# A new order of the work in a banded attention and feed-forward block on one core

### What does this kernel compute?

```python
def _layernorm(x, eps=1e-05): ...                  # no weight, no bias
def attn(x, W_qkv, b_qkv, ln_w, ln_b):             # x: 4 x 1024 x 128
    q, k, v = split(x @ W_qkv + b_qkv)
    scores = einsum('bid,bjd->bij', q, k) / sqrt(128 * 32)
    scores = scores * band_mask(T, 32)             # i - 32 < j <= i, no softmax
    return layer_norm(einsum('bij,bjd->bid', scores, v)) * ln_w + ln_b
def ffn(x, kernel, bias, a, b):                    # kernel 128 x 128, rank 16
    scale = max(abs(kernel)) / 7
    w = clip(round(kernel / scale), -8, 7) * scale
    return x @ w + bias + (x @ a) @ b
xn = _layernorm(x)
out = x + attn(xn, ...) + ffn(xn, ...)
```

### What does the change do?

The steps and their arithmetic stay, and the lists of the engines are ordered anew. Which engine normalises which tile is dealt again. Tiles 0, 1 and 3 and the copy of k go from VectorE to ScalarE; the shift of the first four tiles is formed in two steps on VectorE (negated mean, then times rstd plus one). The group of tiles 16 to 23 becomes two groups of four. On ScalarE's queue the q and k columns of the weights are issued ahead of the bias rows; on the sync queue ln_w follows all of x. One of the filler products of the head is left out and the others are moved. The feed-forward products 0 to 3 stand later in TensorE's list, and product 4 uses bank s_ps[2] in place of y_ps.

```diff
-        BY_ACT = (8, 14, 13, 22, 23, 24)
-        BY_DVE = (1, 0, 2, 3, 5, 6, 10, 17, 20, 27, 30)
-        BY_POOL = (4, 7, 9, 11, 12, 15, 18, 21, 16, 19, 26, 28, 25, 31, 29)
-        GROUPS_OF = ((0, 2), (2, 4), (4, 6), (6, 8), (8, 12), (12, 16), (16, 24), (24, 32))
+        BY_ACT = (1, 0, 3, 5, 15, 18, 21, 20)
+        BY_DVE = (2, 7, 10, 8, 14, 24, 26, 25, 29, 31, 28)
+        BY_POOL = (4, 6, 9, 11, 13, 12, 17, 19, 16, 23, 22, 27, 30)
+        GROUPS_OF = ((0, 2), (2, 4), (4, 6), (6, 8), (8, 12), (12, 16), (16, 20), (20, 24), (24, 32))
...
         # sync queue
-            sp.dma_start(lnw_b[:, :], ln_w...).then_inc(lnw_in, 16)
             for u in range(4, UNITS):
                 sp.dma_start(x_sb[:, u * TILES:(u + 1) * TILES, :], x_v[u]).then_inc(x_in[u], 16)
+            sp.dma_start(lnw_b[:, :], ln_w...).then_inc(lnw_in, 16)
...
         # GpSimd
             normalise(4)
-            normalise(7)
+            normalise(6)
...
+            normalise(13)
             normalise(12)
-            normalise(15)
             inverse_deviation(6)
             first_shift(6)
-            normalise(18)
-            normalise(21)
+            normalise(17)
+            normalise(19)
             normalise(16)
-            normalise(19)
             inverse_deviation(7)
+            first_shift(7)
+            normalise(23)
+            normalise(22)
             second_norm(0)
-            first_shift(7)
+            inverse_deviation(8)
+            first_shift(8)
+            normalise(27)
+            normalise(30)
             second_norm(1)
...
         # ScalarE
+            act.dma_start(wqkv_sb[:, 0:2 * C], w_qkv[:, 0:2 * C]).then_inc(wqk_in, 16)
             act.dma_start(bqkv_rows[:, :], b_qkv...).then_inc(bqkv_in, 16)
-            act.dma_start(wqkv_sb[:, 0:2 * C], w_qkv[:, 0:2 * C]).then_inc(wqk_in, 16)
...
+            evacuate_k()
+            normalise(1)
+            normalise(0)
             evacuate_q()
+            normalise(3)
+            first_xT(0, tz_ps)
+            evacuate_g()
             evacuate_v()
-            evacuate_g()
-            first_xT(0, tz_ps)
             first_xT(1, sx_ps)
+            normalise(5)
             first_z(0, tz_ps)
-            evacuate_wv()
             first_z(1, sx_ps)
             evacuate_xT(1)
-            normalise(8)
+            evacuate_wv()
...
         # VectorE
+            def own_shift(t):
+                dve.wait_ge(rstd_ready, group_of(t) + 1)
+                dve.wait_ge(negated_ready, group_of(t) + 1)
+                nc.vector.scalar_tensor_tensor(shift[:, t:t + 1], negated[:, t:t + 1], rstd[:, t:t + 1], ones[:, 0:1],
+                                               ALU.mult, ALU.add).then_inc(own_shift_ready, 1)
...
             second_norm(4, 0, o_ps[0])
-            finish(1, y_ps)
+            finish(0, y_ps)
             second_norm(4, 1, o_ps[0])
             second_norm(5, 0, o_ps[1])
             second_norm(5, 1, o_ps[1])
+            finish(1, y_ps)
             finish(2, y_ps)
             add_last_eps(0)
-            finish(3, y_ps)
             add_last_eps(1)
             second_norm(6, 0, o_ps[0])
             second_norm(6, 1, o_ps[0])
+            finish(3, y_ps)
             second_norm(7, 0, o_ps[1])
-            finish(4, y_ps)
+            finish(4, s_ps[2])
...
         # TensorE
-            keep_busy(2, tz_ps)
+            keep_busy(1, tz_ps)
...
             project(2, y_ps)
+            keep_busy(2, tz_ps)
             transpose_tiles(tz_ps, 0, HALF)
-            keep_busy(1, sx_ps)
...
-            keep_busy(1, sx_ps)
...
             attention_out(4, o_ps[0])
-            project_z(7)
+            scores(3)
             pe.wait_ge(att_ready, 8)
             attention_out(5, o_ps[1])
-            scores(3)
+            pe.wait_ge(wf_ready, 1)
+            ffn(0, y_ps)
+            pe.wait_ge(mixT_ready, 5)
+            mix_row(3)
             pe.wait_ge(res_ready, 1)
             ffn(1, y_ps)
-            pe.wait_ge(mixT_ready, 5)
-            mix_row(3)
-            pe.wait_ge(res_ready, 2)
-            ffn(2, y_ps)
             pe.wait_ge(att_ready, 10)
             attention_out(6, o_ps[0])
             pe.wait_ge(att_ready, 12)
             attention_out(7, o_ps[1], 0, 1)
+            pe.wait_ge(res_ready, 2)
+            ffn(2, y_ps)
             pe.wait_ge(mixT_ready, 9)
             attention_out(7, sx_ps, 1, 1)
             pe.wait_ge(res_ready, 3)
             ffn(3, y_ps)
-            pe.wait_ge(res_ready, 4)
-            ffn(4, y_ps)
+            pe.wait_ge(mixT_ready, 12)
+            ffn(4, s_ps[2])
```

More of the change, by code:

```diff
@@ L156, in band_block_kernel @@
         negated_ready = sem("negated_ready")
+        own_shift_ready = sem("own_shift_ready")
         shift_dve = sem("shift_dve")
@@ L211, in wait_shift @@
             g = group_of(t)
-            if g < SHIFT_BY_DVE:
+            if g < OWN_SHIFT:
+                engine.wait_ge(own_shift_ready, OWN_ORDER.index(t) + 1)
+            elif g < SHIFT_BY_DVE:
                 engine.wait_ge(shift_dve, g + 1 - OWN_SHIFT)
@@ L321, in _ @@
             mask_below()
+            mask_above()
             inverse_deviation(0)
             inverse_deviation(1)
-            mask_above()
             inverse_deviation(2)
@@ L386, in evacuate_q, with evacuate_k @@
                                      bias=bias_col[:, 0:1]).then_inc(qT_ready, 1)
+            def evacuate_k():
+                act.wait_ge(qkvT_done, 1)
+                nc.scalar.activation(qkvT[:, C:2 * C], o_ps[1][:, 0:C], ACT.Identity, scale=float(C),
+                                     bias=bias_col[:, 1:2]).then_inc(kT_ready, 1)
             def evacuate_v():
@@ L468, in _ @@
             evacuate_sx(1, sx_ps)
-            evacuate_a()
+            normalise(18)
             evacuate_z(3)
@@ L472, in _ @@
             evacuate_xT(4)
-            normalise(22)
-            normalise(23)
+            normalise(21)
+            normalise(20)
+            evacuate_z(4)
             square_sums(1, o_ps[1])
-            evacuate_z(4)
+            evacuate_xT(5)
+            evacuate_wf()
             evacuate_mix(1, 0)
             evacuate_mix(1, 1)
-            evacuate_xT(5)
-            normalise(24)
             evacuate_mix(1, 2)
-            evacuate_wf()
+            evacuate_z(5)
             evacuate_mix(1, 3)
-            evacuate_z(5)
+            evacuate_xT(6)
             square_sums(2, o_ps[0])
-            evacuate_xT(6)
+            evacuate_z(6)
             square_sums(3, o_ps[1])
-            evacuate_z(6)
+            evacuate_xT(7)
             evacuate_mix(2, 0)
             evacuate_mix(2, 1)
-            evacuate_xT(7)
             evacuate_mix(2, 2)
+            evacuate_z(7)
             evacuate_mix(2, 3)
             square_sums(4, o_ps[0])
-            evacuate_z(7)
             square_sums(5, o_ps[1])
@@ L512, in link @@
                 ins.then_inc(dve_chain, 1)
[L514 to L518, removed]
             def moments(t):
@@ L550, in first_plus, with negate_means @@
                 nc.vector.tensor_scalar(shift[:, own], mr[:, own], 1.0, None, ALU.add).then_inc(shift_dve, 1)
-            def negate_shift(t):
+            def negate_means(g):
+                own = slice(*GROUPS_OF[g])
+                dve.wait_ge(stats_ready, g + 1)
+                nc.vector.tensor_scalar(negated[:, own], meanvar[:, own, 0], -1.0, None, ALU.mult).then_inc(negated_ready, 1)
+            def own_shift(t):
                 dve.wait_ge(rstd_ready, group_of(t) + 1)
-                nc.vector.scalar_tensor_tensor(negated[:, t:t + 1], meanvar[:, t, 0:1], rstd[:, t:t + 1], ones[:, 0:1],
-                                               ALU.mult, ALU.subtract).then_inc(negated_ready, 1)
+                dve.wait_ge(negated_ready, group_of(t) + 1)
+                nc.vector.scalar_tensor_tensor(shift[:, t:t + 1], negated[:, t:t + 1], rstd[:, t:t + 1], ones[:, 0:1],
+                                               ALU.mult, ALU.add).then_inc(own_shift_ready, 1)
             def normalise(t):
[L558 to L565, removed]
+                wait_shift(dve, t)
+                nc.vector.tensor_scalar(xt[:, t:t + 1, :], x_sb[:, t:t + 1, :], rstd[:, t:t + 1],
+                                        shift[:, t:t + 1], ALU.mult, ALU.add).then_inc(xt_dve, 1)
             def mask_scores(b, n, bank, first, end):
@@ L614, in _ @@
             add_eps(0)
+            negate_means(0)
             moments(2)
@@ L617, in _ @@
             aggregate(1)
-            negate_shift(1)
-            negate_shift(0)
+            own_shift(1)
             add_eps(1)
-            normalise(1)
-            normalise(0)
+            own_shift(0)
+            negate_means(1)
             moments(4)
             moments(5)
-            evacuate_k()
+            moments(6)
             aggregate(2)
-            moments(6)
+            own_shift(3)
             add_eps(2)
             moments(7)
-            negate_shift(3)
```

(98 more changed lines are left out.)

25 lines of the change are left out of this document (4 added, 21 removed).

### What did one profiled run look like?

One profiled execution on the slowest core, in us unless ns is written; L12 is line 12 of the kernel. 1 busy time (PEld: TensorE's weight loads), 2 busy tenths in 40 slices (PEclk: granted clock), 3 DMA queues, 4 the chain that ended last, 5 costly groups with the idle time before them and its releaser, 6 DMA issues.

```text
span 53.4 us, 1903 instructions
## 1 busy us (share of the span) xinstructions
PE 47.0 (88%) x717; PEld 38.7 (73%) x717; DVE 39.3 (74%) x175; ACT 28.2 (53%) x111; POOL 40.1 (75%) x70
## 2 busy tenths in 40 slices
PE   2999999999999996999999999999999997699200
PEld 2969975658769874859769848987899996699100
DVE  2987999989999998699900499171499932999800
ACT  0290533647494586996748975659902659100000
POOL 5845878489889899999999878708980995999300
PEclk9999999999999999999999999999999999999999
DMA  0489958940000000000000000005100606072894
GB/s 0 117 260 311 309 132 239 318 130 23 12 0 0 0 0 0 18 0 6 0 0 0 12 0 0 0 0 180 23 6 12 195 2 197 0 209 68 253 346 120
DMA packets 9251, 4.67 MB, mean 87 GB/s; under 512 B 517, under 2 KB 9242, under 8 KB 9242
## 3 DMA queue, kind: packets, MB, share of 16 engines
q1 hardware_dynamic: 8532, 4.20, 26.9%
q10 hardware_dynamic: 710, 0.34, 2.2%
HBM read 2.44 MB, written 2.10 MB: 85 GB/s over the span
## 4 chain that ended last, share of the span: by engine, by line
PE 65%; DVE 16%; POOL 9%; issue 3%; DVEq 1%; POOLq 0%
PE o_ps L901 9%; PE y_ps L908 7%; PE tz_ps L791 7%; PE s_ps L799 7%; PE s_ps L864 7%; PE tz_ps L776 6%; DVE res_out L602 5%; POOL xt L293 4%; PE o_ps L765 4%; DVE att L585 3%; POOL rstd L278 3%; DVE stats L526 3%; PE sx_ps L864 3%; PE tz_ps L765 2%; DVE meanvar L533 2%
## 5 line engine op out<-in xcount | busy, mean ns | idle before, releaser
L317 POOL TENSOR_TENSOR att<-att,x_sb 128x512 f32<-128x512 f32 (+1 forms) x9 | 10.2, 1150 | 3.5 <-DVE att L585 3.5
L574 DVE TENSOR_TENSOR sm<-s_ps,mask 128x480 f32<-128x480 f32 (+3 forms) x13 | 6.6, 560 | 6.0 <-PE s_ps L799 6.0
L278 POOL TENSOR_TENSOR rstd<-vareps,minus_half 128x2 f32<-128x2 f32 (+2 forms) x8 | 8.3, 1035 | 2.7 <-DVE vareps L539 2.5
L901 PEld LDWEIGHTS o_ps<-wv_sb,sxT 128*128 128x128 f32 x60 | 7.5, 192 | 2.1 <-issue 1.6
L445 ACT ACTIVATE sq_junk<-o_ps 128x128 f32<-128x128 f32 x30 | 7.9, 287 | 1.9 <-PE o_ps L901 1.8
L585 DVE SCALAR_TENSOR_TENSOR att<-o_ps,rstd,lnw_b 128x128 f32<-128x128 f32 x30 | 8.4, 342 | 0.0
L901 PE MATMUL o_ps<-wv_sb,sxT 128*128 128x128 f32 x60 | 7.9, 276 | 0.0
L526 DVE BATCH_NORM_STATS2 stats<-x_sb 128x6 f32<-128x128 f32 x32 | 7.6, 277 | 0.3 <-DMA x_sb<-in_L_attn_x_dram 0.3
L791 PE MATMUL tz_ps<-xtT,g_sb 128*128 128x512 f32 x14 | 7.7, 628 | 0.1
L293 POOL TENSOR_SCALAR xt<-x_sb,rstd,shift 128x128 f32<-128x128 f32 x15 | 7.3, 494 | 0.5 <-DVE shift L550 0.2
L302 POOL TENSOR_TENSOR rstd<-vareps,minus_half 128x4 f32<-128x4 f32 x7 | 7.1, 1020 | 0.5
(11 more groups left out here) (120 smaller groups left out, 82.9 us busy)
## 6 DMA issues: line engine op xcount, KB each, us to landing
x_sb<-in_L_attn_x_dram SPq DMA_DIRECT2D x7, 256.0 KB, 5.3
out_dram<-res_out SPq DMA_DIRECT2D x7, 256.0 KB, 2.2
x_sb<-in_L_attn_x_dram SPq DMA_DIRECT2D x2, 128.0 KB, 2.6
wqkv_sb<-in_L_attn_W_qkv_dram ACTq DMA_DIRECT2D x1, 128.0 KB, 2.8
out_dram<-res_out SPq DMA_DIRECT2D x1, 128.0 KB, 2.3
out_dram<-res_out ACTq DMA_DIRECT2D x1, 128.0 KB, 2.4
wqkv_sb<-in_L_attn_W_qkv_dram ACTq DMA_DIRECT2D x1, 64.0 KB, 3.3
wf_raw<-in_L_ffn_kernel_dram SPq DMA_DIRECT2D x1, 64.0 KB, 4.0
```

Of the source, the lines that this page charges most:

```text
L278: nc.gpsimd.tensor_tensor(rstd[:, own], vareps[:, own], minus_half[:, 0:end - first], ALU.pow).then_inc(rstd_ready, 1)
L317: nc.gpsimd.tensor_tensor(att[:, own, :], att[:, own, :], x_sb[:, own, :], ALU.add).then_inc(resid_ready, 1)
L901: last = nc.tensor.matmul(bank[:, k * C:(k + 1) * C], sxT[:, col:col + C], wv_sb[:, :], start=True, stop=True)
```

### How fast was the old version?

| | before |
|---|---|
| time, median of 3 runs | 55.42 us (54.91 to 55.66) |
| profiled execution, its own time | 55.19 us |
| its span | 53.4 us |
| TensorE products busy | 47.0 us (88%) |
| GpSimd busy | 40.1 us (75%) |
| VectorE busy | 39.3 us (74%) |
| ScalarE busy | 28.2 us (53%) |
| chain that ended last | TensorE 65%, VectorE 16%, GpSimd 9% |
| granted TensorE clock | full in all 40 slices |

### Faster or slower?

The kernel now needs 0.83% more time.

| | before | after |
|---|---|---|
| time, median of 20 runs | 55.41 us (54.91 to 56.19) | 56.02 us (55.22 to 56.73) |
| profiled execution, its own time | 55.19 us | 56.73 us |
| its span | 53.4 us | 54.5 us |
| TensorE, GpSimd, VectorE, ScalarE busy | 47.0, 40.1, 39.3, 28.2 us | 47.4, 39.6, 40.9, 29.3 us |

The changed kernel takes 1.0083 times the time of the kernel before, 95% interval 1.0043 to 1.0122: slower by about 0.5 us, clear of the noise and inside 2%. Every ratio here is formed from the runs of each kernel within 1.5% of its fastest, while the medians are of all its runs, so the two can differ a little.

A forecast was written before the change was run, and what follows sets the result against it. TensorE was taken to bound the kernel between head and tail, with VectorE full in the tail. Head 0.5, middle 0.45 and tail 0.1 sum to 1.05 us, from 55.42 to 54.4 us, range 53.6 to 55.5.

The forecast's parts named there:

- the head: Start of the kernel: weights issued about 0.6 us sooner and one filler product fewer bring the second z product about 0.5 us earlier.
- ScalarE's longer early list: Head: k, tiles 1, 0 and 3, q, g and v in one ScalarE queue take back part of the gain; no size given.
- The middle: Tiles 16 to 19 no longer wait for a group of eight; the 0.46 us stall before their transposes nearly goes: 0.45 us.
- The tail: Fourth feed-forward product leaves the y bank, removing a 0.78 us stall, but VectorE is full and holds the end: 0.1 us.
- The strongest way to the other side: ScalarE's early queue and VectorE's late tiles cause two stalls of about 0.8 us each, ending at 56.0 us; slower: chance 0.07.

### Why was the prediction wrong?

Forecast were 54.4 us (range 53.6 to 55.5); measured were 56.02 us against 55.41 us before, a ratio of 1.0083 (1.0043 to 1.0122). The direction failed, and the time lies outside the range.

**The cause of the slowdown is the order of two loads at the start.** With the q and k weights issued first on ScalarE's queue and the bias rows second, and nothing else changed, the kernel before takes 1.9% longer (1.0191, interval 1.0127 to 1.0256), about 1.05 us. With only this order undone in the changed kernel, it goes from 1.0083 to 0.9974 (0.9921 to 1.0028), 0.4 to 0.6 us back. With the first tiles given back to VectorE as well, undoing it takes 1.0070 to 0.9960.

**The step that failed: the head, forecast 0.5 us earlier from an earlier issue of the weights.** I read the 0.6 us by which the weights would be issued sooner, and took everything else in the head as fixed. In the trace the projections did not wait for the weights before: filler products ran right up to their start at 4.78 us, and the weights had landed by 4.2 us (issue at 1.39 us plus 2.8 us), so an earlier issue could give nothing but what a shorter filler gave. What it moved was what else was in flight. The bias rows' first use went from 3.04 to 4.01 us, with 0.90 us of TensorE waiting. The first moments of x went from 3.10 to 3.77 us, though x was issued at the same time on another queue: 281 of its packets had started by 2.5 us before, and in the changed kernel only 262 by 3.0 us. The first full z product, the 512-column one with which the stream of units begins, came at 12.52 us instead of 11.38, 1.14 us later in place of 0.5 us earlier.

**These 1.14 us are a sum of three.** The changed kernel with the bias rows put first again tells them apart.

- The order of the loads costs 0.77 us up to the first transposes (7.42 us, and 6.65 us with it undone).
- The profile of the changed kernel has a slower TensorE for longer, which costs 0.93 us from there to the full z product (5.10 us, and 4.17 us, for the same products). A pair of z products of 256 columns took 1.22 us at 8.85 us and 0.60 us at 10.22 us. The profile's own list of clock levels has its first entry, the full level, at 10.13 us, in the kernel before at 7.22 us, with the order undone at 6.82 us. Another profile, with the bias rows first and its first entry at 9.47 us, took 5.05 us for this stretch.
- Against them stands a gain of 0.56 us, as with the order undone the full z product starts at 10.82 us and TensorE changes its speed at nearly the same moment as before. So about the half microsecond of the forecast was in the changed head, but from the shorter and moved filler and the new order of the steps: the weights were issued there at 1.38 us, as before.

The slower TensorE is not shown to follow from the loads. It lasted to 10.13, 9.84, 12.64 and 10.03 us in the four profiles with the weights first, in which TensorE stood 0.29 to 0.90 us for a load, and to 7.22, 6.82 and 7.19 us in three with the bias rows first. But in a fourth of these, with the changed tail put back and the same head, it lasted to 9.47 us, with no such wait. What sets the moment stays open, and it moves the head of a single profile by about 0.9 us.

The Trainium skill, page "DMA: Bandwidth & Descriptors", section "Issuing engines are not separate DMA queues", says that loads issued by different engines run on the same 16 DMA engines and interleave. The trace agrees: the weights issued by ScalarE beside x delayed the first moments of the x issued by the sync engine by 0.67 us. Section "Queues, rings and completion order" of the same page of the Trainium skill says that each DMA engine consumes the descriptors of one ring in order, though a later one may finish its write first. The bias rows agree with it: issued at 1.27 us behind the weights, they landed 2.60 us later, at 3.87 us.

**It is not the wait for the bias alone.** With the loads in the changed order but nothing waiting for the bias rows (the biases left out), the kernel took 56.18 us, ratio 1.0121 (1.0059 to 1.0183), no better than the changed kernel. The first transposes moved only from 7.42 to 7.15 us, since TensorE then stood 0.29 us for the v weights, third on the same queue, which landed at 5.66 us. So 0.50 of the 0.77 us stay without the bias wait. The first x was late too and held ScalarE for 0.45 us, but its tiles were ready 0.4 us before TensorE came to them. What the late x costs by itself was not measured.

**ScalarE's longer early list**, which the prediction named as a drag on the head and as part of the risk, cost nothing measurable. With k and tiles 0, 1 and 3 back on VectorE the time was 1.0070 (1.0031 to 1.0109) against 1.0083, and with the bias rows first as well 0.9960 against 0.9974.

**The middle, forecast 0.45 us, was right in kind.** The stall of 0.46 us in front of the transposes of unit 4 is gone, and the stretch from the first full z product to them is 8.68 us instead of 9.31, 0.63 us shorter.

**The tail, forecast 0.1 us, gave nothing.** The 0.78 us stall of TensorE in front of feed-forward product 4 went, one of 0.34 us in front of product 3 came, and from the transposes of unit 4 to the issue of the last store it is 29.86 us against 29.83. That VectorE holds the tail was right for the kernel before, where the chain that ended last runs on it from 45.10 to 49.84 us. In the changed kernel this chain runs on TensorE from 45.36 to 49.65 us (start, duration, work, of its last rows there):

```profile
46.52 0.89 PE s_ps L918 x8
47.41 0.89 PE tz_ps L918 x8
48.30 1.35 PE s_ps L918 x12
```

Its stall is shorter, but one more feed-forward product of a unit, about 0.9 us, stands behind it.

**The strongest way to the other side was named wrongly**: two stalls of about 0.8 us each, of transposes and attention normalisations in the stream, that would end at 56.0 us. That 56.02 us were measured is luck. The new waits of TensorE in the middle are small (0.20 us at 32.40 us); what was lost was lost ahead of the first full z product.

What stays open: with the loads in their old order the last store was issued 1.16 us earlier than before in the profile, by 0.56 us of head and about 0.6 us of middle, yet the kernel measured 0.1 us faster by ratio (0.9974, whose interval reaches 0.4 us) and 0.2 us slower by the medians of all runs. That profile ended only 0.4 us earlier, as the last stores landed later, and it is one of the faster of its ten runs. In another profile with the same code up to there the first full z product came 1.1 us later, 0.88 us of it by the slower TensorE. Both can eat the gain; their shares were not measured.

### What carries over to other kernels?

Before moving a load forward, ask whether its user waits for it at all; filler work that ends just as the user starts hides that it does not. Then ask what shares the DMA engines with it in that microsecond: a 1.5 KB load that everything hangs on belongs in front of a 128 KB one, and a big load beside the first x delays x though it is on another queue. Try such a swap alone before joining it to a new order of everything else. And before reading a gain or a loss off the start times of two profiles, compare how long one and the same product takes in both: where it takes twice as long in one of them, part of the difference is the speed of TensorE and not the change.

### What did the runs show of the hardware?

TensorE begins at about half its later speed, and the moment at which it changes differs from profile to profile, also with the same code ahead of it: 6.82 and 9.47 us in two kernels with the same head, 12.64 us at the latest. The clock column of the profile does not show this, the durations of the products do (1.22 and 0.60 us for the same pair).

With 128 KB of weights issued at the same time as x, the DMA engines together moved 0.07 MB between 1.0 and 2.5 us, and 0.14 MB with the 1.5 KB bias load in front (the changed kernel and the one before). By 3.0 us it was 0.25 against 0.18 MB. So the total was not lower in the longer stretch, and x had its first 256 packets about half a microsecond later.

The time that the last stores take to land came in two sizes. Page rows (KB each, us from issue to landing) of the changed kernel:

```profile
out_dram<-res_out SPq DMA_DIRECT2D x1, 128.0 KB, 3.3
```

of the kernel before with the weights first:

```profile
out_dram<-res_out SPq DMA_DIRECT2D x1, 128.0 KB, 2.3
```

and of the changed kernel with the bias rows first and the old tail:

```profile
out_dram<-res_out SPq DMA_DIRECT2D x1, 128.0 KB, 3.8
```

In the changed kernel and in the last of these a transfer of instructions runs on one of the DMA engines among those stores. Queue row of the changed kernel, 50 to 51 us:

```profile
q14 instruction: 1, 0.01, 3.5%
```

and of the one with the old tail, 51 to 52 us:

```profile
q14 instruction: 1, 0.01, 6.0%
```

6.0% of 16 engines in 1 us are about 0.96 us of one engine. Where such a transfer started in the 2 us up to the final issue (four of eight profiles), the last store of the sync queue took 3.3 to 3.8 us; in the other four, with it earlier or behind that issue, 2.3 to 2.5 us. This is a coincidence seen in eight profiles, not a cause that was tested.
